# The second feed-forward product of a hybrid attention block, from fp32 to high and low fp32r parts

## The chip, the cores and the metric

The kernel runs on one core of one Trainium2 chip. The metric is the device time of one execution in microseconds (us), the median of the runs shown. Engines are named as in the profile: PE is TensorE, DVE VectorE, ACT ScalarE, POOL GpSimd, and SP the engine that issues the DMAs.

## The reference

The input x is 2 x 2048 x 128, fp32. Four blocks add to it, each on the layer norm of x: a self-attention with the scores of all 2048 tokens, a two-layer block `_L0_ffn_ref`, a value-weighting block, and `_L0_ffn_ref` again with the same weights. Cut to what matters here, one layer of `_L0_ffn_ref` is:

```python
HEADS, DIM_HEAD, WINDOW, HID = 8, 64, 64, 341
def _layer(x, wqkv, qs, ksc, wo, lg, lb, w1, b1, w2, b2):
    q, k, v = jnp.split(shift_token(x) @ wqkv, 3, axis=-1)
    q, k = l2norm(q) * qs, l2norm(k) * ksc
    q, k = rotary_xpos(q, k)                  # cosine and sine products, added
    x = x + local_attention(q, k, v) @ wo     # windows of 64, softmax over 128 keys
    h = layernorm(shift_token(x)) * lg + lb
    a, g = jnp.split(h @ w1 + b1, 2, axis=-1)
    return x + (a * gelu(g)) @ w2 + b2        # the second product: hidden 341 -> 128
```

## The kernel before

Activations lie transposed, 128 features on the partitions and tokens along the row. The program runs in five parts, closed off from each other by semaphores: load, self-attention, the layers (pass u = 0), the value weighting, and the layers again (u = 1). The change lies mainly in the layers, `layers_pe`, `layers_act`, `layers_dve`, `layers_pool` and `layers_sp`, one function for each engine.

A pass runs over 64 tiles of 128 tokens (two layers of 32) in 68 steps, as a software pipeline whose order is written out by hand: in step s PE takes the scores of tile s-3 (L827), takes off their maxima (L834), projects queries and keys of tile s (L199 to L201), turns the result of tile s-4 (L860), makes the values of tile s-2 (L199 to L201 again), projects out tile s-4 (L871), forms the maxima of tile s-2 (L796, L801) and gathers tile s-3 (L852). Every four tiles make a chunk C of 512 columns, whose feed-forward part is laid into later steps: `chunk_at(s, r)` gives the chunk for which s = 4C + r. The last chunk is worked in two halves, behind the last step, together with the two chunks before it. In a step s divisible by four PE also runs the second product of chunk (s - 16) / 4 (L914).

Products that need fp32 accuracy are mostly made by `halves` (L198): both operands are kept as a high fp32r part and a low fp32r remainder, and three fp32r products are added up. Only a few, the second product among them, take fp32 operands as they are; one such product of 512 columns shows as two matmul instructions.

A tile's way through the other engines, with the lines the prediction uses:

- ACT squares the projection (L1059), DVE sums the squares (L1259), ACT makes the reciprocal norm (L1064, L1066), DVE scales by it (L1266).
- The rotation: POOL multiplies by the sine (L1438, in `rope`), DVE by the cosine (L1276, both operands in SBUF), and POOL adds the two in two instructions (L1444, in the same `rope`). `rope(s - 1)` stands near the head of each step of POOL's list.
- In the next step ACT casts the sum to bf16 (L1072) and copies it to PSUM (L1079), DVE takes the remainder (L1283), and SP turns both by transposing DMAs (L706, L709).
- DVE reduces the maxima (L1295); ACT takes the exponentials (L1093), for which the gather and the values of the next tile wait; DVE divides (L1302, L1305), ACT copies the turned result (L1098), DVE adds the output projection (L1311).

The feed-forward of a chunk: ACT evicts the gate (L1137) and applies the gelu (L1143) between two table loads, DVE multiplies the linear half by it (L1329, `gated`) into three buffers `BL.hf` of 114, 114 and 113 rows, PE runs the second product, and DVE adds it in (L1339). Parts 0 and 1 are written in steps with s = 4C + 13, part 2 with s = 4C + 14, and the product runs with s = 4C + 16. In the second layer POOL also adds the finished chunk to the residual (L1470). POOL's L1456, L1460, L1449 and L1464 and ACT's L1105, L1110 and L1129 split other operands into parts.

In the load part SP also fetches w2, six DMAs behind some fifty others. In self-attention ACT and POOL split the projection weights from a staging buffer `BS.stage` (L507, L561), and POOL scales 16 rotation tables per layer (L554) between a load and a store of SP's.

Of the kernel before, what the change touches and what calls it, by code (L numbers as in the profile page):

```python
# [29 lines left out]
UNDER = 19616  # L30
# [20 lines left out]
def build(nc, a, out):  # L51
    ctx = ExitStack()
    with ctx:
        def sb(name, shape, dt=F32):
# [8 lines left out]
            "w_hi w_lo w_g w_c w_1h w_1l w_bm w_bb "  # L63
# [3 lines left out]
            "ff_cen ff_sq ff_var ff_ln ff_rs ff_nf nh_hi nh_lo ff_g ff_ev ff_ge ff_l ff_hf ff_m2 ff_out "  # L67
# [12 lines left out]
        w2 = sb("w2", [114, 2, 3, D])  # L80
# [28 lines left out]
        with x_scope:  # L109
# [22 lines left out]
            with ExitStack() as sc:  # L132
                BL = Names(sq=arena(sc, [NH * 2, DH]), qn=arena(sc, [NH * 2, DH]),
                           ta=[arena(sc, [NH * 2, DH]) for _ in range(2)], qh=arena(sc, [2 * NH * DH], BF16), ql=arena(sc, [2 * NH * DH], BF16),
                           tc=arena(sc, [NH * 2, DH]),
                           ss=arena(sc, [2, 32]), H=arena(sc, [2, 4, RQ * 128 + 64], BF16),
                           L=arena(sc, [2, 4, RQ * 128 + 64], BF16), mx=[arena(sc, [8], BF16) for _ in range(2)],
                           va=[arena(sc, [NH, DH + 1]) for _ in range(2)], vs=[arena(sc, [NH, DH + 1]) for _ in range(2)],
                           PT=[arena(sc, [2, 512]) for _ in range(2)], rc=[arena(sc, [2, 4, 1]) for _ in range(2)],
                           o=arena(sc, [2, 4, DH]), ot=arena(sc, [4, 128]),  # L140
                           tb=[arena(sc, [4 * DH]) for _ in range(4)], ysl=arena(sc, [CH]), ysf=arena(sc, [CH]),
                           hf=[arena(sc, [CH]) for _ in range(3)])
                rows4 = lambda ap: ap.rearrange("p a b c -> p (a b c)")
                BM = Names(sq=[BL.PT[0][:, 0, :], BL.PT[0][:, 1, :], BL.PT[1][:, 0, :]],
                           rs=[BL.PT[1][:, 1, :], rows4(BL.o), BL.ot.rearrange("p a b -> p (a b)")])
# [58 lines left out]
        def load_sp(e):  # L204
# [12 lines left out]
            for l in range(2):  # L217
                for i in range(3):
                    e.e.dma_start(w2[0:CW[i], l, i, :], a["L0_ffn_w2"][l, C0[i]:C0[i] + CW[i], :]).then_inc(S.ld_w2, 16)
# [189 lines left out]
        def self_attention_sp(e, stage):  # L409
# [23 lines left out]
            for l in range(2):  # L433
                e.wait_ge(S.w_lo, l)
                e.e.dma_start(BS.stage, a["L0_ffn_wqkv"][l]).then_inc(S.ld_attw, 16)
                e.e.dma_start(wo[:, l, :, :], a["L0_ffn_wo"][l].rearrange("(c p) d -> p c d", p=128)).then_inc(S.ld_attw, 16)
                if l == 0:
                    layer_turns(0)
                e.wait_ge(S.ld_attw, 32 * (l + 1))
            layer_turns(1)  # L440
            e.wait_ge(S.tr_st, 16 * 2 * NT)

# [43 lines left out]
        def self_attention_act(e, stage):  # L486
            others_ended(e, stage)
            for t in range(NTT):
# [15 lines left out]
                if t in (4, 12):  # L504
                    l = t // 8
                    e.wait_ge(S.ld_attw, 32 * (l + 1))
                    e.e.copy(wqh[:, l, :], BS.stage).then_inc(S.w_hi, 1)  # L507
            act_end(e)
# [38 lines left out]
        def self_attention_pool(e, stage):  # L547
# [19 lines left out]
            scale_turns(1)  # L567
            plain_pool(e, x1, 1, (0, 2))
# [34 lines left out]
        def product(p, i):  # L603

            if p < NC - 1:
                return BL.hf[i][0:CW[i], :]
# [5 lines left out]
        def fed(t, p):  # L612
            return t[:, 0, (2 + p % 2) * CH:(3 + p % 2) * CH] if p < NC - 1 else t[:, 0, cols(p)]

# [126 lines left out]
        def layers_pe(e, stage, u, k):  # L741
# [167 lines left out]
            def second(C, bank):  # L909
                l = layer_of(C)  # L910
                e.wait_ge(S.ld_w2, 16 * 6)
# [116 lines left out]
            if u == 1:  # L1028
                e.wait_ge(S.ff_ge, 3 * (NP * u + Z1) + 1)
# [13 lines left out]
        def layers_act(e, stage, u, k):  # L1043
# [114 lines left out]

            plain_act(e, x1, k, (4, 6) if u == 0 else (0, 2, 4, 6))
# [3 lines left out]
            for s in range(STEPS):  # L1163
# [50 lines left out]
            B, Z0, Z1 = NC - 2, NC - 1, NC  # L1214
            deviation(Z0, 1)
# [19 lines left out]
        def layers_dve(e, stage, u, k):  # L1235
# [84 lines left out]
            def gated(C, i, bank):  # L1320
# [4 lines left out]
                if C < NC - 1:  # L1325
                    e.wait_ge(S.ff_m2, NP * u + C)
# [68 lines left out]

            def split_normed(p):
# [20 lines left out]
            for i, bank in enumerate((2, 0, 5)):  # L1417
                gated(Z1, i, bank)
            add_second(B, 4)
            add_second(Z0, 7)  # L1420
# [6 lines left out]
        def layers_pool(e, stage, u, k):  # L1427
# [4 lines left out]
            def rope(i):  # L1432
# [6 lines left out]
                                  sin.to_broadcast([128, 2, NH, DH]), ALU.mult).then_inc(S.la_tc, 1)  # L1439
                e.wait_ge(S.la_ta, g + 1)  # L1440
# [24 lines left out]

            def add_residual(C):
# [6 lines left out]
            for s in range(STEPS):  # L1473
                if chunk_at(s, 11) is not None:
                    low_normed(chunk_at(s, 11))
                if 0 <= s - 1 < TS:
                    rope(s - 1)
# [7 lines left out]
                if s == STEPS - 2:  # L1485
                    low_for_feed_forward(NC - 1)
            add_residual(NC - 2)
            add_residual(NC - 1)
            if u == 0:
# [405 lines left out]
```

## Time and profile before

| | |
|---|---|
| median of 3 runs | 1556.6 us (1555.36 to 1556.81) |
| the profiled execution's own time | 1558.34 us |
| its span, first to last instruction | 1556.5 us |
| mean granted TensorE clock | 0.978 of full speed |
| bytes read from and written to HBM | 27.29 MB, 6.29 MB |

The span is what the views of the profile divide up; start times are microseconds from its beginning. A timeline row gives start, duration, engine, line, operation, operands and count, and in brackets the idle time before it and what ended that. Durations of consecutive instructions on one engine can overlap a little, since an instruction's end is recorded after the next has begun; what one of them costs its engine is then the distance of the starts. In the chain of waits such overlaps are taken out.

### The profile page before, as it was taken

Reading aid. Unit: us, or ns where it says so; the run is one execution under the profiler, and the core shown is the slowest. Engines: PE = TensorE matmul, PEld = TensorE weight load, DVE = VectorE, ACT = ScalarE, POOL = GpSimd, SP = SyncE. Lnnn points to the kernel's source line nnn. Section 1 sums busy time; section 2 is a strip of 40 time slices with the busy share of each in tenths; the row PEclk is TensorE's granted clock in tenths of the full one; section 3 lists DMA queues with packets and bytes.
Section 4 is the critical chain, followed back from the end, with each engine's and each line's share of the span. In section 5 each row is a group of like instructions: output and inputs, shape, how many; then the busy total and the mean of one; then the engine's idle time right before and its main releaser. Section 6 shows DMA issues by size and latency. Waiting matters only on the chain.

```text
span 1556.5 us, 46462 instructions
## 1 busy us (share of the span) xinstructions
PE 1438.8 (92%) x18975; PEld 1118.7 (72%) x18975; DVE 1290.2 (83%) x1692; ACT 1237.4 (79%) x1834; POOL 895.0 (57%) x626
## 2 busy tenths in 40 slices
PE   5999997899999999999998757899999999999998
PEld 3777874777777777777776554677777777777776
DVE  6778758888899888988985866889899998988984
ACT  4886867688888888888885757788888888888884
POOL 4333105576666666776762545676666666666761
PEclk9999999999999999999999878999999999999999
DMA  4312003576676666757550003666667566675562
GB/s 115 112 51 85 18 5 75 121 131 120 121 129 127 118 122 127 125 119 127 115 107 18 0 5 69 134 126 120 121 129 125 118 126 124 124 124 121 115 111 67
DMA packets 359855, 157.46 MB, mean 101 GB/s; under 512 B 299410, under 2 KB 335836, under 8 KB 359644
## 3 DMA queue, kind: packets, MB, share of 16 engines
q1 hardware_dynamic: 359644, 154.51, 49.7%
q8 instruction: 150, 2.46, 0.7%
q14 instruction: 61, 0.50, 0.1%
HBM read 27.29 MB, written 6.29 MB: 22 GB/s over the span
## 4 chain that ended last, share of the span: by engine, by line
PE 58%; DVE 20%; issue 6%; ACT 5%; SPq 5%; DMA 4%; POOL 2%; DVEq 0%; POOLq 0%; ACTq 0%
PE PS L199 8%; PE PS L201 7%; PE PS L200 7%; PE PS L852 6%; PE PS L914 5%; PE PS L871 5%; DMA t<-t 3%; PE PS L827 3%; PE PS L834 3%; DVE t L1276 3%; DVE t L1283 2%; DVE t L1259 2%; DVE t L1266 2%; PE PS L860 2%; SPq L706 2%
## 5 line engine op out<-in xcount | busy, mean ns | idle before, releaser
L1444 POOL TENSOR_TENSOR t<-t 128x512 f32<-128x512 f32 x256 | 321.1, 1275 | 189.7 <-DVE t L1276 189.4
L1438 POOL TENSOR_TENSOR t<-t 128x1024 f32<-128x1024 f32 x128 | 309.0, 2414 | 164.5 <-DVE t L1266 164.4
L1276 DVE TENSOR_TENSOR t<-t 128x1024 f32<-128x1024 f32 x128 | 206.9, 1617 | 0.1
L199 PE MATMUL PS<-wqh,HH 128*128 128x512 f32 x384 | 178.0, 464 | 15.8 <-DVE t L1266 9.5
L1259 DVE TENSOR_REDUCE t<-t 128x16 f32<-128x1024 f32 x128 | 154.7, 1209 | 31.4 <-ACT t L1059 31.4
L1295 DVE TENSOR_REDUCE t<-PS 128x8 bf16<-128x1024 f32 x128 | 156.1, 1219 | 20.4 <-PE PS L801 20.4
L1059 ACT ACTIVATE t<-PS 128x1024 f32<-128x1024 f32 x128 | 131.6, 1028 | 49.2 <-PE PS L201 49.1
L1283 DVE TENSOR_TENSOR t<-t,PS 128x1024 bf16<-128x1024 f32 x128 | 155.1, 1212 | 7.9 <-ACT PS L1079 7.7
L1093 ACT ACTIVATE t<-PS 128x1024 f32<-128x1024 f32 x128 | 131.6, 1028 | 36.0 <-PE PS L834 32.4
L1072 ACT CAST t<-t 128x1024 bf16<-128x1024 f32 x128 | 133.8, 1046 | 27.6 <-POOL t L1444 26.9
L1266 DVE SCALAR_TENSOR_TENSOR t<-t,PS 128x1024 f32<-128x1024 f32 x128 | 154.9, 1210 | 0.6 <-ACT t L1066 0.6
L852 PE MATMUL PS<-t 128*64 128x65 f32 x4096 | 147.5, 224 | 8.2 <-DVE t L1329 6.0
L201 PE MATMUL PS<-wqh,HL 128*128 128x512 f32 x384 | 153.2, 399 | 0.0
L200 PE MATMUL PS<-wql,HH 128*128 128x512 f32 x384 | 153.0, 398 | 0.0
L871 PEld LDWEIGHTS PS<-t,wo 128*128 128x128 f32 x1024 | 130.7, 191 | 30.2 <-issue 12.5
L1079 ACT CAST PS<-t 128x1024 f32<-128x1024 bf16 x128 | 130.2, 1017 | 25.7 <-DVE t L1295 15.6
L852 PEld LDWEIGHTS PS<-t 128*64 128x64 f32 x4096 | 129.8, 137 | 23.5 <-DVE t L1329 14.3
L871 PE MATMUL PS<-t,wo 128*128 128x128 f32 x1024 | 139.1, 279 | 4.2 <-ACT t L1098 4.0
L827 PEld LDWEIGHTS PS<-t 64*128 64x128 bf16 x6144 | 108.2, 95 | 14.2
L827 PE MATMUL PS<-t 64*128 64x64 bf16 x6144 | 111.3, 190 | 0.0
L525 DVE TENSOR_TENSOR t<-t 128x1024 fp32r<-128x1024 f32 x64 | 80.9, 1273 | 34.7 <-ACT t L500 34.5
L199 PEld LDWEIGHTS PS<-wqh,HH 128*128 128x128 f32 x384 | 73.6, 192 | 42.8 <-DVE t L1266 14.3
(242 smaller groups left out, 3400.9 us busy)
## 6 DMA issues: line engine op xcount, KB each, us to landing
t<-t SPq DMA_DIRECT2D x254, 130.0 KB, 2.4
t<-turns SPq DMA_DIRECT2D x128, 128.0 KB, 2.9
t<-yT SPq DMA_DIRECT2D x108, 128.0 KB
t<-t SPq DMA_TRANSPOSE x304, 3.4
t<-in_c_rope SPq DMA_DIRECT2D x32, 128.0 KB, 2.2
turns<-t SPq DMA_DIRECT2D x32, 128.0 KB, 2.1
t<-in_L_attn_a_x SPq DMA_DIRECT2D x4, 512.0 KB, 7.1
t<-yT SPq DMA_DIRECT2D x16, 127.8 KB
```

Of the source, the lines that this page charges most:

```text
L199: e.matmul(o, ah, bh, start=not more, stop=False, skip_group_check=True)
L200: e.matmul(o, ah, bl, start=False, stop=False, skip_group_check=True)
L201: return e.matmul(o, al, bh, start=False, stop=stop, skip_group_check=True)
L827: e.e.matmul(PS[:, 4 + s, 128 * c + 64 * w:128 * c + 64 * w + 64], kx[rows[s], 1, c, ks], qx[rows[s], 0, c, qs], start=False, stop=False, ...
L852: mm = e.e.matmul(PS[rows[w], 6 + h // 4, 65 * (h % 4):65 * (h % 4) + 65], BL.PT[i % 2][:, h % 2, qs], V[:, h, :], start=True, stop=True, ...
L871: mm = e.e.matmul(PS[:, 5, 0:128], wo[:, l, j, :], BL.ot[:, j, :], start=(j == 0), stop=(j == 3))
L1259: e.e.tensor_reduce(ss[:, 0:16], BL.sq, AX.X, ALU.add).then_inc(S.la_ss, 1)
L1266: e.e.scalar_tensor_tensor(BL.qn, ss[:, 16:32].rearrange("p (a o) -> p a o", o=1) .to_broadcast([128, 2 * NH, DH]), 1e12, PS[:, 0:2, :].re ...
L1276: e.e.tensor_tensor(BL.ta[i % 2].rearrange("p (x h) d -> p x h d", x=2), BL.qn.rearrange("p (x h) d -> p x h d", x=2), cos.to_broadcast([1 ...
L1283: o = e.e.tensor_tensor(BL.ql, BL.ta[i % 2].rearrange("p a b -> p (a b)"), PS[:, 2:4, :].rearrange("p a b -> p (a b)"), ALU.subtract)
L1438: e.e.tensor_tensor(BL.tc.rearrange("p (x h) d -> p x h d", x=2), BL.qn.rearrange("p (x h) d -> p x h d", x=2), sin.to_broadcast([128, 2, ...
L1444: e.e.tensor_tensor(tv[:, :, 32 * s:32 * s + 32], tv[:, :, 32 * s:32 * s + 32], BL.tc[:, :, 32 * (1 - s):32 * (1 - s) + 32], ALU.add).then ...
```

## The change

The weights w2 are kept as high and low fp32r parts. They are loaded during self-attention into the staging buffer once it is free, cast by ACT behind tiles 18 and 22, and subtracted by POOL behind the second layer's tables. The gated product is split too: ACT copies it to a high fp32r part (`high_hidden`) and POOL subtracts that to a low part (`low_hidden`), part 0 with s = 4C + 14, part 1 with 4C + 15, part 2 with 4C + 16. ACT's copy stands right behind the exponentials; POOL's `rope` is cut into `sine` and `turned_sums`, and the subtraction stands between them. The parts lie in unused halves of `HH` and `HL`. The second product is nine fp32r matmuls and waits for the low parts. The buffers for the product shrink from three to two, and `gated` waits for the low part of two products earlier. In a pass's end the order is written out anew, with the last two halves' low parts made by DVE.

```diff
-        w2 = sb("w2", [114, 2, 3, D])
+        w2h = sb("w2h", [114, 2, 3, D], F32R)
+        w2l = sb("w2l", [114, 2, 3, D], F32R)
...
-                           hf=[arena(sc, [CH]) for _ in range(3)])
+                           hf=[arena(sc, [CH]) for _ in range(2)])
...  load_sp
-            for l in range(2):
-                for i in range(3):
-                    e.e.dma_start(w2[0:CW[i], l, i, :], ...).then_inc(S.ld_w2, 16)
...  self_attention_sp, before layer_turns(1)
+            e.wait_ge(S.w_lo, 2)
+            for l in range(2):
+                for i in range(3):
+                    e.e.dma_start(raw_w2(l)[0:CW[i], i, :], ...).then_inc(S.ld_w2, 16)
...  self_attention_act, in the loop over tiles
+                if t in (18, 22):
+                    l = (t - 16) // 4
+                    e.wait_ge(S.ld_w2, 16 * 6)
+                    e.e.copy(w2h[:, l, 0:2, :], raw_w2(l)[0:114, 0:2, :])
+                    e.e.copy(w2h[0:CW[2], l, 2, :], raw_w2(l)[0:CW[2], 2, :]).then_inc(S.w_2h, 1)
...  product
-                return BL.hf[i][0:CW[i], :]
+                return BL.hf[(p + i) % 2][0:CW[i], :]
...  second, in layers_pe
-                    e.wait_ge(S.ff_hf, 3 * (NP * u + C) + i + 1)
-                    mm = e.e.matmul(PS[:, bank, wide(C)], w2[0:CW[i], l, i, :], product(C, i), start=i == 0, stop=i == 2)
+                    e.wait_ge(S.ff_lo, 3 * (NP * u + C) + i + 1)
+                    wd = slice(0, CW[i])
+                    mm = halves(e.e, PS[:, bank, wide(C)], w2h[wd, l, i, :], w2l[wd, l, i, :], hidden(HH, C, i), hidden(HL, C, i),
+                                more=i > 0, stop=i == 2)
...  layers_act
+            def high_hidden(C, i):
+                n = 3 * (NP * u + C) + i
+                e.wait_ge(S.ff_hf, n + 1)
+                e.wait_ge(S.ff_m2, NP * u + min(C, NC - 2))
+                e.e.copy(hidden(HH, C, i), product(C, i)).then_inc(S.ff_hi, 1)
...  layers_act, in a step, between exps(s - 3) and squares(s)
+                for i in range(3):
+                    if chunk_at(s, 14 + i) is not None:
+                        high_hidden(chunk_at(s, 14 + i), i)
...  layers_act, behind the last step
+            high_hidden(NC - 3, 2)
             deviation(Z0, 1)
...
             e.e.preload_act_table_set("natural_log_exp_and_others")
+            high_hidden(B, 0)
+            high_hidden(B, 1)
             deviation(Z1, 7)
             e.e.preload_act_table_set("gelu_and_others")
             for i, bank in enumerate((1, 6, 3)):
                 gelu_there(Z0, i, bank)
+            high_hidden(B, 2)
             for i, bank in enumerate((1, 6, 3)):
                 gelu_there(Z1, i, bank)
+            for i in range(3):
+                high_hidden(Z0, i)
+            for i in range(3):
+                high_hidden(Z1, i)
...  gated, in layers_dve
-                if C < NC - 1:
-                    e.wait_ge(S.ff_m2, NP * u + C)
+                if C < NC - 2 or C == NC - 2 and i < 2:
+                    e.wait_ge(S.ff_lo, n - 2 + 1)
...  layers_pool, in a step
-                    rope(s - 1)
+                    sine(s - 1)
+                for i in range(3):
+                    if chunk_at(s, 14 + i) is not None:
+                        low_hidden(chunk_at(s, 14 + i), i)
+                if 0 <= s - 1 < TS:
+                    turned_sums(s - 1)
```

## Rows read from the trace of the kernel before

**Rows 1.** The page, busy time of each engine.

```profile
PE 1438.8 (92%) x18975; PEld 1118.7 (72%) x18975; DVE 1290.2 (83%) x1692; ACT 1237.4 (79%) x1834; POOL 895.0 (57%) x626
```

**Rows 2.** Busy time by stretch: PE, PEld, DVE, ACT, POOL; PE clock, DMA share, GB/s.

```profile
420.00:500.00 80.00, 79.57 (x1251) 62.61 (x1245) 72.34 (x85) 69.32 (x101) 54.07 (x36) 1.00 0.67 124
```

**Rows 3.** Chain of waits, start and length: second products, and an fp32r product before one.

```profile
414.80 0.23 PE PS L201
...
415.02 2.62 PE PS L914 x6
...
450.58 2.62 PE PS L914 x6
...
665.04 2.61 PE PS L914 x6
...
700.91 2.63 PE PS L914 x6
```

**Rows 4.** Groups by line and shape: busy us, mean ns | idle before.

```profile
L1129 ACT CAST HH<-t 128x512 fp32r<-128x512 f32 x30 | 18.4, 615 | 0.4 <-DVE t L1318 0.4
...
L1460 POOL TENSOR_TENSOR HL<-t,HH 128x512 fp32r<-128x512 f32 x30 | 38.4, 1280 | 2.4
```

**Rows 5.** Timeline of POOL, step 3 of a first-layer period.

```profile
438.96 2.40 POOL L1438 TENSOR_TENSOR t<-t 128x1024 f32<-128x1024 f32 x1 [0.64 <-DVE t L1266]
442.53 2.52 POOL L1444 TENSOR_TENSOR t<-t 128x512 f32<-128x512 f32 x2 [1.16 <-DVE t L1276]
```

**Rows 6.** Timeline of DVE: the cosine product in three steps.

```profile
415.44 1.22 DVE L1276 TENSOR_TENSOR t<-t 128x1024 f32<-128x1024 f32 x1
...
440.77 1.67 DVE L1276 TENSOR_TENSOR t<-t 128x1024 f32<-128x1024 f32 x1
...
709.29 2.46 DVE L1276 TENSOR_TENSOR t<-t 128x1024 f32<-128x1024 f32 x1
```

**Rows 7.** Timelines of POOL and DVE, the second layer's weights in self-attention.

```profile
111.65 3.52 POOL L561 TENSOR_TENSOR wql<-t,wqh 128x1536 fp32r<-128x1536 f32 x1 [24.10 <-ACT wqh L507]
115.12 2.61 POOL L565 TENSOR_TENSOR t<-t,vec 128x682 f32<-128x682 f32 x2
...
111.75 3.50 DVE L535 TENSOR_SCALAR t<-t 128x128 f32<-128x128 f32 x1
...
121.54 0.29 DVE L535 TENSOR_SCALAR t<-t 128x128 f32<-128x128 f32 x1
```

**Rows 8.** Timeline of ACT: step 1 (first row), then step 3's end and step 0.

```profile
422.74 1.03 ACT L1093 ACTIVATE t<-PS 128x1024 f32<-128x1024 f32 x1
...
445.07 1.05 ACT L1072 CAST t<-t 128x1024 bf16<-128x1024 f32 x1 [0.42 <-POOL t L1444]
...
447.30 1.03 ACT L1093 ACTIVATE t<-PS 128x1024 f32<-128x1024 f32 x1
...
448.80 1.03 ACT L1059 ACTIVATE t<-PS 128x1024 f32<-128x1024 f32 x1 [0.47 <-PE PS L201]
```

**Rows 9.** Timelines of POOL and PE, a second-layer period.

```profile
707.02 1.29 POOL L1470 TENSOR_TENSOR x<-x,yT 128x512 f32<-128x512 f32 x1
708.25 2.41 POOL L1438 TENSOR_TENSOR t<-t 128x1024 f32<-128x1024 f32 x1
...
714.25 1.15 PE L852 MATMUL PS<-t 128*64 128x65 f32 x32 [0.51 <-DVE t L1329]
```

**Rows 10.** Timelines of PE and DVE, a first-layer period: values product; DVE's waits.

```profile
424.18 0.39 PE L199 MATMUL PS<-wqh,HH 128*128 128x512 f32 x1
...
427.87 0.29 DVE L1311 TENSOR_TENSOR yT<-PS,yT 128x128 f32<-128x128 f32 x1 [0.36 <-PE PS L871]
...
444.08 0.29 DVE L1311 TENSOR_TENSOR yT<-PS,yT 128x128 f32<-128x128 f32 x1 [0.51 <-PE PS L871]
```

**Rows 11.** Timeline of PE, the end of the first pass.

```profile
842.49 0.37 PE L199 MATMUL PS<-HH,w1h 128*114 128x256 f32 x1 [1.06 <-ACT t L1150]
```

**Rows 12.** Waits in total: us, times, longest; the exponentials of self-attention.

```profile
ACT t L495 <- PE PS L201: 30.7, 40, 7.4
```

More of the change, by code:

```diff
@@ L29 @@
 NC = 2 * NCH
-UNDER = 19616
+UNDER = 19104
 def Names(**kw):
@@ L62, in build @@
             "sa_tr sa_tok sa_sc sa_ex sa_hi sa_lo sa_z sa_n sa_pv sa_out "
-            "w_hi w_lo w_g w_c w_1h w_1l w_bm w_bb "
+            "w_hi w_lo w_g w_2h w_2l w_c w_1h w_1l w_bm w_bb "
             "tb_ld tr_ld tr_sc tr_st ys_l sl_hi sl_lo ys_f sf_hi sf_lo "
@@ L439, in self_attention_sp, with raw_w2 @@
                 e.wait_ge(S.ld_attw, 32 * (l + 1))
+            e.wait_ge(S.w_lo, 2)
+            for l in range(2):
+                for i in range(3):
+                    e.e.dma_start(raw_w2(l)[0:CW[i], i, :], a["L0_ffn_w2"][l, C0[i]:C0[i] + CW[i], :]).then_inc(S.ld_w2, 16)
             layer_turns(1)
             e.wait_ge(S.tr_st, 16 * 2 * NT)
+        def raw_w2(l):
+            return BS.stage[:, 384 * l:384 * l + 384].rearrange("p (i d) -> p i d", d=D)
         def self_attention_pe(e, stage):
@@ L567, in self_attention_pool @@
             scale_turns(1)
+            for l in range(2):
+                e.wait_ge(S.w_2h, l + 1)
+                e.e.tensor_tensor(w2l[:, l, 0:2, :], raw_w2(l)[0:114, 0:2, :], w2h[:, l, 0:2, :].bitcast(F32), ALU.subtract)
+                e.e.tensor_tensor(w2l[0:CW[2], l, 2, :], raw_w2(l)[0:CW[2], 2, :], w2h[0:CW[2], l, 2, :].bitcast(F32),
+                                  ALU.subtract).then_inc(S.w_2l, 1)
             plain_pool(e, x1, 1, (0, 2))
@@ L603, in product @@
         def product(p, i):
+            if p == NC - 2 and i == 2:
+                return BL.o.rearrange("p b h d -> p (b h d)")[0:CW[i], :]
             if p < NC - 1:
-                return BL.hf[i][0:CW[i], :]
+                return BL.hf[(p + i) % 2][0:CW[i], :]
             return BL.PT[p - NC + 1][0:CW[i], i // 2, i % 2 * CH // 2:(i % 2 + 1) * CH // 2]
@@ L613, in fed, with hidden @@
             return t[:, 0, (2 + p % 2) * CH:(3 + p % 2) * CH] if p < NC - 1 else t[:, 0, cols(p)]
+        def hidden(t, p, i):
+            if p < NC - 1:
+                return t[0:CW[i], 1, i * CH:(i + 1) * CH]
+            return t[0:CW[i], i // 2, (1, 3, 3)[i] * CH:((1, 3, 3)[i] + 1) * CH][:, cols(p)]
         def chunk_at(s, r):
@@ L1028, in layers_pe @@
             if u == 1:
-                e.wait_ge(S.ff_ge, 3 * (NP * u + Z1) + 1)
                 result(5, 1)
@@ L1394, in layers_dve, with low_hidden @@
                     result(3, 1)
+            def low_hidden(p, i):
+                e.wait_ge(S.ff_lo, 3 * (NP * u + NC - 1))
+                e.wait_ge(S.ff_hi, 3 * (NP * u + p) + i + 1)
+                e.e.tensor_tensor(hidden(HL, p, i), product(p, i), hidden(HH, p, i).bitcast(F32),
+                                  ALU.subtract).then_inc(S.ff_lo, 1)
             def split_normed(p):
@@ L1418, in layers_dve @@
                 gated(Z1, i, bank)
+            for i in range(3):
+                low_hidden(Z0, i)
             add_second(B, 4)
+            for i in range(3):
+                low_hidden(Z1, i)
             add_second(Z0, 7)
@@ L1430, in layers_pool, with sine @@
             hi = lambda i: TS * u + i
-            def rope(i):
+            def sine(i):
                 g = hi(i)
@@ L1439, in rope, with turned_sums @@
                                   sin.to_broadcast([128, 2, NH, DH]), ALU.mult).then_inc(S.la_tc, 1)
+            def turned_sums(i):
+                g = hi(i)
                 e.wait_ge(S.la_ta, g + 1)
@@ L1464, in low_normed, with low_hidden @@
                 e.e.tensor_tensor(fed(HL, C), BF.nf, fed(HH, C).bitcast(F32), ALU.subtract).then_inc(S.nh_lo, 1)
+            def low_hidden(C, i):
+                e.wait_ge(S.ff_hi, 3 * (NP * u + C) + i + 1)
+                e.e.tensor_tensor(hidden(HL, C, i), product(C, i), hidden(HH, C, i).bitcast(F32),
+                                  ALU.subtract).then_inc(S.ff_lo, 1)
             def add_residual(C):
@@ L1476, in layers_pool @@
                 if 0 <= s - 1 < TS:
-                    rope(s - 1)
+                    sine(s - 1)
+                for i in range(3):
+                    if chunk_at(s, 14 + i) is not None:
+                        low_hidden(chunk_at(s, 14 + i), i)
+                if 0 <= s - 1 < TS:
+                    turned_sums(s - 1)
                 if chunk_at(s, 8) is not None:
@@ L1486, in layers_pool @@
                     low_for_feed_forward(NC - 1)
+            low_hidden(NC - 3, 2)
             add_residual(NC - 2)
             add_residual(NC - 1)
+            for i in range(3):
+                low_hidden(NC - 2, i)
             if u == 0:
```

5 lines of the change are left out of this document (2 added, 3 removed).

## The prediction

> **What bounds the kernel now.** I read the page's totals first. TensorE (PE) leads with 92% of the span, VectorE (DVE) has 83%, ScalarE (ACT) 79%, GpSimd (POOL) 57% [rows 1]. Read as a list, that says: take work from PE, give it to POOL. Then I read the busy time by stretch. In the layers' steady state PE is busy 79.6 us of 80 at full clock, DVE 72.3, ACT 69.3, POOL 54.1 [rows 2]. So PE bounds this stretch, but DVE and ACT are within 15% of it, and which wait ends last has to be read step by step. The chain of waits gives the period, that is one 512-column chunk, four steps: 35.56 us in the first layer (415.02 to 450.58) and 35.87 in the second (665.04 to 700.91) [rows 3].
>
> I name the four steps by s modulo 4. Step 0 holds the second product. In it the copy of hidden part 2 is new; part 0's falls in step 2, part 1's in step 3.
>
> **What the change takes off PE.** The old product is 3 fp32 products, which are 6 instructions, 2.62 us [rows 3]. The new one is 9 fp32r instructions over the same 512 columns. The nearest row is one of the first product's kind, 0.23 us from start to start [rows 3]; 9 x 0.23 = 2.07, or 2.15 with a slower first. So 0.5 us goes from each period. There are 12 full periods in each of the two passes (s = 16 to 60), so the most that steady state can give is 24 x 0.5 = 12 us.
>
> **What it adds, and where it is hidden.** ACT gets three copies per chunk of about 0.51 us each (0.615 the instruction, overlapping the next by 0.1) and POOL three subtractions of 1.28 [rows 4]. On totals both fit: ACT 1.5 and POOL 3.8 us in a period in which ACT has over 4 and POOL over 11 idle. The POOL one is put between the sine product (L1438) and the rotary sums (L1444), where POOL stood idle 1.16 us in step 3 [rows 5]. That gap would cover it nearly whole, if it were free.
>
> It isn't. In the gap DVE runs the cosine product L1276, with two operands in SBUF. In step 3 L1276 starts at 440.77 and takes 1.67 us, ending 1.08 us after POOL's L1438 (438.96 + 2.40 = 441.36); in step 0, with POOL idle, the same instruction takes 1.22 [rows 5, 6]. In the second layer it begins under L1438 earlier still and takes 2.46, again ending 1.09 after it [rows 6, 9]. So it doesn't run beside POOL, it stands until POOL's instruction ends. The Trainium skill (SBUF — State Buffer, "SBUF: two separate sides") has this as an exclusive lock on the port pair that DVE and GpSimd share, held for a whole instruction, so that the loser waits; that rule speaks against this change. By it the sum is the one I make here, and if the two only slowed each other in part it would be the rival of the free gap.
>
> Who goes first at the boundary? While POOL ran L561 for 3.52 us and had L565 queued right behind it, DVE's L535 stood 3.50 us and was done at 115.25; alone it takes 0.29 [rows 7]. POOL's L565 shows as started at 115.12 but DVE got through first. I take that: DVE's waiting L1276 goes at the end of the sine, the new subtraction after it, then L1444. In steps 2 and 3 L1444 comes 1.27 us later. The other order is a rival.
>
> **Step 2.** The sums come 1.2 later; ACT's L1072 that needs them comes 0.9 later, since it was not waiting there, and DVE's L1283 in step 3 some 0.4. DVE itself is otherwise untouched in step 2, and step 3 still begins on time.
>
> **Step 3 into step 0.** Sums at 442.53 + 1.27, end 446.3. ACT's L1072 had waited 0.42 for exactly this [rows 8], so it moves the full 1.27, L1079 behind it, and the exponentials L1093 from 447.30 to about 448.55. Now the copy of part 2, 0.51. The squares L1059 had waited 0.47 for PE, which swallows most of that: 448.80 becomes 450.0, so +1.2 [rows 8]. From here to the exponentials of step 1 ACT has no other gap: bias, values, norms, table load, three gelus, two casts, table load. Those exponentials stood at 422.74, one period on 458.30, and come at 459.5, ending 460.55.
>
> **Step 1, first layer.** PE's values product waits for them. It stood at 424.18, so 459.74, with 0.35 in hand after the exponentials' end [rows 8, 10]; it now comes at 460.6, +0.86. PE arrives 0.5 earlier for its cheaper product and waits it away. Behind it in PE's order are the centring, a first product, maxima, output projection and gather. DVE's L1311 had waited 0.36 for that projection [rows 10], so DVE loses about 0.6 (some slack in PE's order comes off the 0.86), and from L1311 DVE runs without a gap through step 2 into step 3, where the loop closes. A period of the first layer grows by **0.6**.
>
> **Step 1, second layer.** Here step 0 of POOL ends with a residual sum L1470, and the next sine starts right behind it at 708.25, without a wait [rows 9]. DVE's norms wait for ACT's squares, so step 0's L1276 comes 1.2 later; the sums, L1456, L1460, L1470, the sine and DVE's L1276 of step 1 follow it back to back. PE's gather waits 0.51 for DVE's gated products behind that [rows 9], and DVE has no gap up to step 3. The 1.2 passes whole: a period grows by **1.2**.
>
> **Edges.** At each pass's end ACT does two new copies (1.0 us) ahead of the last deviation, and PE there was already waiting 1.06 for the gelus that follow [rows 11]; after the gelus come six copies of 256 columns, DVE subtractions, and PE's four products in this part save about 1.5 together (two of 512 columns at 0.5, two of 256 at half). I take +1 per pass; bounds -1 (the saving alone) to +3 (all copies on the path). In self-attention ACT gets four copies in two steps, together no wider than two and a half of the copies above, and POOL four subtractions; ACT's exponentials there wait 30.7 us for PE, 40 times [rows 12]. I take 0, bounds 0 and +1.3 for the copies with that cover gone. The six loads of w2 leave SP's list at the start and come back ahead of the second layer's 16 table loads, where SP's transposes have not begun and PE waits for no table: 0, and with that cover gone the six issues.
>
> **Sum.** 7 periods of the first layer x 0.6 + 5 of the second x 1.2 = 10.2 per pass, 20.4 for both, plus 2 for the ends: +22.4. The profiled execution took 1558.34, 1.7 over the median 1556.6 of the runs shown. 1558.3 + 22.4 = 1580.7 against that execution, 1.7 less against the median: 1579, and I say 1580. The unknowns within this case: if ACT's and PE's slacks are each 0.4 larger, 24 x 0.4 = 10 less; if the transposes that SP issues behind the later casts come late for the next scores, about as much more: 1568 to 1592.
>
> **Rivals.**
> *The gap is free* (not slower). L1276 and the new subtraction share the time from 441.36 to 442.53, so L1444 moves by 0.1 only. ACT's copy in step 0 then uses up the 0.47 and PE keeps its 0.5: 24 x 0.5 = 12, so 1545. It decides where POOL's idle time before L1444 goes to nothing while L1276 stays at 1.67. For it: POOL's 1.16 gap and PE's 99% [rows 2, 5]; against: 1.22 against 1.67 and 2.46 [rows 6].
> *POOL goes first.* The subtraction follows the sine at once and L1276 stands 1.27 longer in steps 2 and 3. DVE has no gap in step 2 and 0.51 in step 3 [rows 10], so 1.27 + 0.76 = 2.0 a period, 24 x 2.0 = 48, with the ends 50: 1607. For it: POOL's next instruction is ready at once, and I found one boundary of this kind only; against: that one [rows 7].
> *Slack swallows it.* The 0.5 from PE and waits that I count as closed (0.47, 0.42, 0.35, 0.36) cover the 1.27 + 0.51: within 3 us of 1557. Against: each of these waits is already spent in the steps above.
>
> **How the numbers follow.** Later sums with DVE first 0.52, POOL first 0.14, free gap 0.2, slack 0.1, and 0.04 for a worse end of a pass or queue, which is slower. The range 1546 to 1605 takes in the forecast's own 1568 to 1592, the near half of POOL-first, slack, and part of the free gap. A difference under 0.2%, about 3 us, can't be told from none. Faster by more: the free gap and a little of slack, 0.22; the same: 0.08; slower: 0.70.
>
> **What would show it.** Right: in steps 2 and 3 the order sine, L1276, subtraction, sums, the sums about 1.3 later after L1276 than now; ACT's L1072 waiting for them in most steps; exponentials of step 1 later against PE, PE waiting for ACT at the values product; PE's busy share down from 99%; the second layer's period grown by twice the first's. Wrong: periods near 35.1 and PE still without gaps, with L1444 starting within 0.2 us of where it does now after L1276.

## The result, and the profile after

The changed kernel takes 1576.79 us (median of 4 runs, 1575.96 to 1577.42), the kernel before beside it 1555.98: a ratio of 1.0131, 95% interval 1.0117 to 1.0145. That is 20.8 us slower. The profiled execution of the changed kernel has a span of 1575.4 us against 1556.5.

The page's totals, as [rows 1] has them for the kernel before:

```profile
PE 1444.4 (92%) x19077; PEld 1136.1 (72%) x19077; DVE 1302.1 (83%) x1704; ACT 1277.7 (81%) x1940; POOL 1061.0 (67%) x720
```

POOL gained 166 us (1061.0 - 895.0); the new subtraction alone shows 126.9 + 40.7. Groups of the changed kernel by line and shape (busy us, mean ns | idle before):

```profile
L1521 POOL TENSOR_TENSOR HL<-t,HH 114x512 fp32r<-114x512 f32 x60 | 126.9, 2117 | 27.2 <-ACT HH L1186 26.9
...
L1521 POOL TENSOR_TENSOR HL<-t,HH 113x512 fp32r<-113x512 f32 x30 | 40.7, 1357 | 10.0 <-ACT HH L1186 10.0
...
L1186 ACT CAST HH<-t 114x512 fp32r<-114x512 f32 x60 | 36.4, 610 | 0.0
```

The subtraction of 113 rows (part 2) has a mean of 1.36 us; those of 114 rows (parts 0 and 1) have as many columns and a mean of 2.12. The timelines of a second-layer period of the changed kernel show why: POOL, then DVE, then ACT, in steps 3 and 0 (the last POOL and DVE rows are of step 1):

```profile
730.04 2.41 POOL L1488 TENSOR_TENSOR t<-t 128x1024 f32<-128x1024 f32 x1
732.46 2.21 POOL L1521 TENSOR_TENSOR HL<-t,HH 114x512 fp32r<-114x512 f32 x1
734.64 2.50 POOL L1497 TENSOR_TENSOR t<-t 128x512 f32<-128x512 f32 x2
...
744.17 2.52 POOL L1497 TENSOR_TENSOR t<-t 128x512 f32<-128x512 f32 x2 [1.79 <-DVE t L1316]
...
748.56 1.29 POOL L1528 TENSOR_TENSOR x<-x,yT 128x512 f32<-128x512 f32 x1
749.81 2.40 POOL L1488 TENSOR_TENSOR t<-t 128x1024 f32<-128x1024 f32 x1
...
732.09 1.44 DVE L1316 TENSOR_TENSOR t<-t 128x1024 f32<-128x1024 f32 x1
...
735.71 0.29 DVE L1351 TENSOR_TENSOR yT<-PS,yT 128x128 f32<-128x128 f32 x1 [1.05 <-PE PS L893]
...
741.74 1.22 DVE L1299 TENSOR_REDUCE t<-t 128x16 f32<-128x1024 f32 x1 [1.12 <-ACT t L1082]
742.87 1.22 DVE L1316 TENSOR_TENSOR t<-t 128x1024 f32<-128x1024 f32 x1
...
750.34 2.96 DVE L1316 TENSOR_TENSOR t<-t 128x1024 f32<-128x1024 f32 x1
...
737.17 1.05 ACT L1095 CAST t<-t 128x1024 bf16<-128x1024 f32 x1 [1.21 <-POOL t L1497]
...
740.17 0.61 ACT L1186 CAST HH<-t 113x512 fp32r<-113x512 f32 x1
740.68 1.03 ACT L1082 ACTIVATE t<-PS 128x1024 f32<-128x1024 f32 x1
```

The same instructions one period of the kernel before:

```profile
725.14 2.40 POOL L1438 TENSOR_TENSOR t<-t 128x1024 f32<-128x1024 f32 x1 [0.60 <-DVE t L1266]
728.70 2.51 POOL L1444 TENSOR_TENSOR t<-t 128x512 f32<-128x512 f32 x2 [1.16 <-DVE t L1276]
...
731.24 1.05 ACT L1072 CAST t<-t 128x1024 bf16<-128x1024 f32 x1 [0.37 <-POOL t L1444]
...
735.02 1.03 ACT L1059 ACTIVATE t<-PS 128x1024 f32<-128x1024 f32 x1 [0.48 <-PE PS L201]
```

To read this, subtract. In the kernel before the sums start 3.56 us after the sine (728.70 - 725.14), in the changed one 4.60 us (734.64 - 730.04): the subtraction put them off by 1.04. It is so in every step 2 and 3 of the first pass's periods: 4.57 to 4.61 us from sine to sums, where the kernel before has 3.53 to 3.58. The order is the forecast one: the sine ends at 732.45, DVE's cosine product (L1316, 732.09 + 1.44) ends at 733.53, the subtraction at 734.67, the sums follow. So L1521 did not run for 2.21 us; it stood about 1.1 us behind the cosine and ran for about 1.1. ACT's cast of the sums, L1095, then waits 1.21 for the sums where it waited 0.37, and behind the exponentials the new copy of part 2 (740.17) uses up the 0.48 that the squares used to wait for PE. DVE's norms wait 1.12 for those squares. From DVE's cosine (742.87) POOL runs sums, two instructions for the fed piece, residual and sine back to back, and DVE's next cosine stands 2.96 us beside that sine. That is one loop, and in these rows neither PE nor the second product is in it.

Over the whole span, three groups of waits of the changed kernel, in us, times and longest:

```profile
ACT t L1095 <- POOL t L1497: 71.5, 96, 1.5
...
DVE yT L1351 <- PE PS L893: 47.3, 53, 3.3
...
PEld PS L200 <- ACT t L1121: 32.6, 56, 1.6
```

The first was 26.9 us (69 times) in the kernel before, the second 34.2, the third 7.7 (30 times).

**Where the 18.9 us of span went.** I mark each period by the start of DVE's sum that adds the second product (L1339 before, L1379 after). The changed kernel's first pass has its first mark, the last of the first layer and the last of the second at:

```profile
382.27 0.75 DVE L1379 SCALAR_TENSOR_TENSOR yT<-PS,vec,yT 128x512 f32<-128x512 f32 x1 [0.52 <-PE PS L202]
...
634.80 0.75 DVE L1379 SCALAR_TENSOR_TENSOR yT<-PS,vec,yT 128x512 f32<-128x512 f32 x1 [0.54 <-PE PS L202]
...
781.24 0.75 DVE L1379 SCALAR_TENSOR_TENSOR x<-PS,vec,x 128x512 f32<-128x512 f32 x1 [0.54 <-PE PS L202]
```

In the kernel before they start at 382.12, 631.83 and 775.33. The delay is 0.15 at the first, 5.91 at the last: 11 periods added 5.76. The second pass adds 5.78 in the same way. From the last of these to the last sum of a pass it is 79.52 us instead of 74.76 (+4.76) and 81.74 instead of 77.99 (+3.75), and the stretch between the passes is 1.30 shorter. 0.15 + 5.76 + 4.76 - 1.30 + 5.78 + 3.75 = 18.9. What shortened the stretch between the passes I did not look into.

The same marks for every kernel of this study, in us. First layer: mean of 6 periods; second: mean of 4; end: from the last mark to the pass's last sum. Pass 1 / pass 2.

| kernel | first layer | second layer | end |
|---|---|---|---|
| before | 35.67 / 35.59 | 35.88 / 35.98 | 74.76 / 77.99 |
| changed | 36.08 / 36.09 | 36.61 / 36.60 | 79.52 / 81.74 |
| pool_cut | 35.48 / 35.34 | 35.93 / 35.86 | 79.77 / 79.01 |
| act_cut | 35.70 / 35.64 | 36.18 / 36.20 | 78.92 / 79.83 |
| both_cut | 35.32 / 35.43 | 35.86 / 35.87 | 79.73 / 79.00 |
| sums_first | 35.83 / 35.79 | 36.37 / 36.34 | 79.01 / 81.27 |
| act_early | 35.87 / 35.83 | 36.39 / 36.40 | 78.43 / 81.33 |
| early | 35.41 / 35.34 | 35.86 / 35.90 | 77.86 / 80.81 |
| tail_only | 36.07 / 36.08 | 36.62 / 36.62 | 76.80 / 79.59 |
| early_tail | 35.37 / 35.30 | 35.88 / 35.86 | 75.17 / 79.05 |
| before_res | 35.73 / 35.67 | 35.63 / 35.71 | 76.20 / 77.74 |
| early_tail_res | 35.32 / 35.40 | 35.31 / 35.43 | 74.58 / 79.16 |

The first mark itself lies between 379.48 and 383.84 in these twelve executions, so a single span says less than a period does.

### The profile page after: what moved, and what is told of

Same layout as the page of the kernel before. It is cut to its first block, busy times and chain, and to the rows that moved or that the text cites. A ratio compares the mean times of both kernels' runs of the same rounds, so it can differ in the third digit from the quotient of the medians.

```text
span 1575.4 us, 46848 instructions
## 1 busy us (share of the span) xinstructions
PE 1444.4 (92%) x19077; PEld 1136.1 (72%) x19077; DVE 1302.1 (83%) x1704; ACT 1277.7 (81%) x1940; POOL 1061.0 (67%) x720
## 4 chain that ended last, share of the span: by engine, by line
PE 45%; DVE 16%; ACT 13%; POOL 10%; issue 10%; DMA 3%; SPq 2%; DVEq 0%; ACTq 0%; POOLq 0%
PE PS L200 8%; PE PS L202 6%; PE PS L201 6%; POOL t L1497 5%; PE PS L893 5%; POOL t L1488 4%; PE PS L874 3%; DVE t L1306 3%; ACT t L1095 2%; PE PS L849 2%; DMA t<-t 2%; ACT PS L1102 2%; DVE t L1316 2%; ACT t L1116 2%; DVE t L1335 2%
## 5 line engine op out<-in xcount | busy, mean ns | idle before, releaser
L1316 DVE TENSOR_TENSOR t<-t 128x1024 f32<-128x1024 f32 x128 | 206.1, 1610 | 0.1
L1521 POOL TENSOR_TENSOR HL<-t,HH 114x512 fp32r<-114x512 f32 (+1 forms) x90 | 167.6, 1864 | 37.2 <-ACT HH L1186 37.0
L1095 ACT CAST t<-t 128x1024 bf16<-128x1024 f32 x128 | 133.8, 1046 | 72.3 <-POOL t L1497 71.5
```

The costliest lines, as they stand in the source:

```text
L1316: e.e.tensor_tensor(BL.ta[i % 2].rearrange("p (x h) d -> p x h d", x=2), BL.qn.rearrange("p (x h) d -> p x h d", x=2), cos.to_broadcast([1 ...
L1521: e.e.tensor_tensor(hidden(HL, C, i), product(C, i), hidden(HH, C, i).bitcast(F32), ALU.subtract).then_inc(S.ff_lo, 1)
```

## Experiments

Theory at the start: POOL's subtraction, put off by DVE's cosine product, delays the sums and with them the step. Rival 1: ACT's copies are what costs. Rival 2: the product from parts itself, on PE.

**pool_cut, act_cut, both_cut: each half of the split cut to 16 columns.**

```diff
 def low_hidden(C, i):              # pool_cut
+    w = slice(0, 16 if C < NC - 3 else None)
-    ...(hidden(HL, C, i), product(C, i), hidden(HH, C, i).bitcast(F32), ...
+    ...(hidden(HL, C, i)[:, w], product(C, i)[:, w], hidden(HH, C, i).bitcast(F32)[:, w], ...
 def high_hidden(C, i):             # act_cut
+    w = slice(0, 16 if C < NC - 3 else None)
-    e.e.copy(hidden(HH, C, i), product(C, i)).then_inc(S.ff_hi, 1)
+    e.e.copy(hidden(HH, C, i)[:, w], product(C, i)[:, w]).then_inc(S.ff_hi, 1)
```

> The changed kernel with GpSimd's subtractions cut to 16 of 512 columns in all chunks but the last three of a pass (the low parts of the other columns are left out); ScalarE's copies stay whole. Theory: as with the sums first, 1551 to 1563 us. Rival 1 (ScalarE's copies): 1574 to 1578 us. Rival 2 (TensorE's product): 1574 to 1578 us.

> The changed kernel with ScalarE's copies of the products cut to 16 of 512 columns in all chunks but the last three of a pass (the high parts of the other columns are left out); GpSimd's subtractions stay whole. Theory: the subtractions still push the sums, 1568 to 1577 us; a gain of some us at most, since a copy of 0.5 us stands behind the late exponentials. Rival 1: 1551 to 1563 us. Rival 2: 1574 to 1578 us.

> Both cuts at once: copies and subtractions of 16 of 512 columns in all chunks but the last three of a pass (high and low parts of the other columns are left out). TensorE's product from parts is whole. Theory: what is left is TensorE's saving of about 0.5 us in up to 24 periods and the late ends of the passes, 1549 to 1560 us. Rival 1: the same as cutting ScalarE's copies alone. Rival 2 (the product from parts costs on TensorE): 1570 us or more.

Measured against the kernel before on the same chip: pool_cut 0.9989 (0.9978 to 1.0000; 1557.64 against 1558.35), act_cut 1.0034 (1.0021 to 1.0046; 1563.54), both_cut 0.9984 (0.9973 to 0.9995; 1556.24). Rival 2 falls: PE's product is whole in all three. Rival 1 alone falls by pool_cut, where ACT's copies are whole. But the theory falls in its simple form too, and act_cut is outside its 1568 to 1577. Cutting POOL's half takes back all of the loss, and cutting ACT's half, which the theory gave a gain of some us at most, takes back 15 of the 20. By the ratios the two cuts give 22 and 15 of a loss of 20, and both together 23: these can't be two separate prices. They fit two delays one behind the other in one loop, with a slack between. The rows above give the sizes: the sums come 1.04 late, which reaches the exponentials of step 0 as 0.84 (739.25 after and 733.51 before, 5.74 apart, where the sines of step 3 are 4.90 apart); the copy adds 0.51 behind them, and the squares had 0.48 in hand. Without the copy 0.84 - 0.48 is left, 0.36 a period of the second layer, and act_cut shows 0.30 and 0.22 (36.18 - 35.88, 36.20 - 35.98). Without the subtraction the copy alone fits into the 0.48, and pool_cut shows 0.05 or less.

both_cut also shows what a subtraction's duration is made of. POOL's timeline, steps 3, 0 and 1, where each subtraction has the same 16 columns:

```profile
726.81 1.21 POOL L1523 TENSOR_TENSOR HL<-t,HH 114x16 fp32r<-114x16 f32 x1
728.02 2.50 POOL L1498 TENSOR_TENSOR t<-t 128x512 f32<-128x512 f32 x2
...
734.99 0.23 POOL L1523 TENSOR_TENSOR HL<-t,HH 113x16 fp32r<-113x16 f32 x1
...
743.47 2.41 POOL L1489 TENSOR_TENSOR t<-t 128x1024 f32<-128x1024 f32 x1
```

In step 0, with no cosine under way, it takes 0.23; in step 3, where DVE's cosine is waiting at the end of the sine, 1.21. About 1 us of that is standing, and it costs nothing there, because the sums had to wait for the same cosine.

**sums_first: the subtractions of parts 0 and 1 behind the sums.** It is so in all chunks but the last three of a pass. So that DVE doesn't wait for the later subtractions, part 2's product goes into the buffer of the feed-forward's squares (`BF.sq`), and ACT's squares wait until it has been subtracted.

```diff
-    for i in range(3): (low_hidden at step 14 + i)
+    low_hidden of part 2 at step 16
     turned_sums(s - 1)
+    low_hidden of parts 0 and 1 at steps 14 and 15
```

> The changed kernel with GpSimd's two subtractions of parts 0 and 1 behind the rotary sums of their step instead of ahead of them (in all chunks but the last three of a pass); part 2 stays where it is. Theory (GpSimd's subtraction, drawn out by VectorE's cosine product, delays the sums, and these the whole step): the steady state of both passes comes back to the old period of 35.5 to 35.9 us or below it by up to the 0.5 us that TensorE saves, the ends of the passes stay 6 us late, so 1551 to 1563 us. Rival 1 (ScalarE's copies are what costs): they are all still there, 1574 to 1578 us. Rival 2 (the product from parts itself, on TensorE): 1574 to 1578 us.

Measured: 1.0067 (1.0051 to 1.0082; 1567.5 against 1558.35), half of the loss. Neither number was right. The sums were back in time, but the second layer kept 0.4 to 0.5 us a period. POOL and PE in step 3:

```profile
731.14 1.28 POOL L1525 TENSOR_TENSOR HL<-t,HH 114x512 fp32r<-114x512 f32 x1
732.38 1.27 POOL L1506 TENSOR_TENSOR HL<-t,HH 128x512 fp32r<-128x512 f32 x1
...
733.70 0.50 PE L200 MATMUL PS<-wqh,HH 128*128 128x512 f32 x1 [0.35 <-POOL HL L1506]
```

Now the subtraction stands ahead of L1506, the low part of the next attention piece, and PE waits for that: PE's weight loads wait for it 27 times, 14.3 us in all, where the kernel before has 3 times and 1.7. The wait had moved to the next customer in POOL's queue. The copies on ACT were also still there, but in step 0 the squares behind the copy (735.41) wait another 0.49 for PE, so the copy is not what makes them late in that step.

**act_early and early: the copies, then the subtractions too, at times when their engine stood idle.** In `early` ACT copies part i in step 13 + i, one step sooner; part 0 goes ahead of the logarithm of step 13, where ACT waited 1.06 us in the second layer and 0.29 in the first. POOL subtracts parts 0 and 1 behind the sums of steps 13 and 14. Nothing is left out, and no buffer is added. `act_early` has the copies alone.

```diff
 # ScalarE, both kernels
-    if chunk_at(s, 14 + i) is not None: high_hidden(chunk_at(s, 14 + i), i)      # i = 0, 1, 2
+    if chunk_at(s, 13 + i) is not None: high_hidden(chunk_at(s, 13 + i), i)      # i = 1, 2
...
+    if chunk_at(s, 13) is not None: high_hidden(chunk_at(s, 13), 0)
     rnorms(s)
 # GpSimd, early only
+    low_hidden of part 2 at step 16
     turned_sums(s - 1)
+    low_hidden of parts 0 and 1 at steps 13 and 14
```

> The changed kernel with ScalarE's copies one step earlier, as above, and GpSimd's subtractions where the change put them, between sine and sums. Theory as it now stands (two delays in series): about what cutting the copies gave, 1560 to 1566 us, since the copies no longer stand between the exponentials and the squares. Rival (the forecast's: the subtraction alone pushes the step, the copies only add to one wait): 1573 to 1578 us.

> The changed kernel, nothing left out, each step of the split moved to where its engine stood idle in the kernel before: ScalarE's copy of part i in step 13+i of its chunk instead of 14+i (part 0 ahead of the logarithm of step 13, where ScalarE waited 1.07 us for VectorE), GpSimd's subtractions of parts 0 and 1 behind the rotary sums of steps 13 and 14, that of part 2 left between sine and sums of step 16, where GpSimd waited 2.8 us. Theory as it now stands (subtractions that push the sums, and copies that stand behind the exponentials, lie one behind the other in the loop of a period, so each costs only while the other's delay is there too): the steady state comes to that of the kernel with both cut, 1553 to 1560 us, with the ends of the passes still some us late. Rival (any full-size subtraction on GpSimd costs, wherever it stands, by keeping VectorE off memory): as with the sums first, 1565 to 1570 us. Rival (any full-size copy on ScalarE costs 0.5 us a step, wherever it stands): 1570 to 1577 us.

Measured: act_early 1.0066 (1.0046 to 1.0086; 1567.5 against 1557.24), early 0.9989 (0.9976 to 1.0001; 1555.88). `early` is where the amended theory put it, and both its rivals fall: a full-size subtraction and a full-size copy cost nothing in steady state where the engine had time. `act_early` lies between its two numbers. Its second layer kept 0.4 to 0.5 us a period, by a second path that the first had hidden. PE's and DVE's timelines in step 3, ACT's in step 0:

```profile
733.44 0.49 PE L200 MATMUL PS<-HH,w1h 128*114 128x512 f32 x1 [0.27 <-ACT t L1121]
...
735.32 0.29 DVE L1352 TENSOR_TENSOR yT<-PS,yT 128x128 f32<-128x128 f32 x1 [1.05 <-PE PS L893]
...
740.05 1.03 ACT L1082 ACTIVATE t<-PS 128x1024 f32<-128x1024 f32 x1 [0.18 <-PE PS L202]
```

Step 2's late sums reach step 3's exponentials; behind these and the copy stands ACT's copy of the attention result (L1121), PE waits for it, and DVE waits 1.05 for PE's output projection instead of 0.55. In step 0 the squares, with no copy ahead of them, wait for the late PE. The changed kernel has the same waits of PE and DVE (733.84, and 735.71 above), but there the squares follow the copy without a wait. This path is read from the rows; no run has it alone.

**tail_only and early_tail: the ends of the passes.** There DVE splits the last two normed pieces of 256 columns. In the kernel before that took 0.29 and 0.42 us; in the changed one, DVE's, POOL's and PE's timeline at the end of the first pass:

```profile
842.02 1.43 DVE L1444 CAST HH<-t 128x256 fp32r<-128x256 f32 x1
843.49 1.40 DVE L1446 TENSOR_TENSOR HL<-t,HH 128x256 fp32r<-128x256 f32 x1
...
850.60 0.97 DVE L1444 CAST HH<-t 128x256 fp32r<-128x256 f32 x1
...
842.02 2.58 POOL L1528 TENSOR_TENSOR x<-x,yT 128x512 f32<-128x512 f32 x2
...
848.92 2.50 POOL L1521 TENSOR_TENSOR HL<-t,HH 114x512 fp32r<-114x512 f32 x2 [4.33 <-ACT HH L1186]
...
852.18 0.34 PE L200 MATMUL PS<-HH,w1h 128*114 128x256 f32 x1 [2.31 <-DVE HL L1446]
...
854.00 0.41 PE L200 MATMUL PS<-HH,w1h 128*114 128x256 f32 x1
854.21 0.41 PE L201 MATMUL PS<-HL,w1h 128*114 128x256 f32 x1
```

Each cast ends just behind POOL's instruction beside it (843.45 behind 842.02 + 1.29 = 843.31; 851.57 behind 851.42), and PE waits 2.31 for the second split. Before, this instruction of PE waited 1.06, for ACT [rows 11]. And behind the long wait the granted clock falls: from 853.3 to 855.3 it is 0.50, the 1.2 GHz level, and the products there start 0.21 apart instead of 0.12. The edit gives the three copies of chunk NC - 2 to DVE, behind its gated products, and lets POOL subtract that chunk only after DVE's last split:

```diff
 # ScalarE: high_hidden(B, 0..2) left out
 # VectorE, behind gated(B, 2, 0)
+    for i in range(3): high_hidden(B, i)
 # GpSimd
+    e.wait_ge(S.nh_lo, NP * u + NC + 1)
     for i in range(3): low_hidden(NC - 2, i)
```

> The changed kernel with that edit of the pass ends alone. Theory: the changed kernel less 2 to 6 us, 1571 to 1575 us. Rival (TensorE's instructions): 1576 to 1578 us.

> The same, and at the end of each pass the three copies of the chunk before the last pair go from ScalarE (ahead of the last deviation) to VectorE (behind its gated products), and GpSimd's subtractions of that chunk start only when VectorE has split the last normed piece. Theory: the 3 to 5 us by which the ends were late (VectorE's 128x256 split at 1.0 to 1.4 us beside GpSimd instead of 0.3 to 0.4, and 1.14 us of copies ahead of the deviation) mostly go: 2 to 8 us below the kernel without this edit, 1547 to 1556 us. Rival (the ends are late because TensorE has more instructions there): the same as without the edit, within 1 us.

Measured: tail_only 1.0097 (1.0078 to 1.0117; 1572.39 against 1557.24), about 5 us below the changed kernel; early_tail 0.9973 (0.9962 to 0.9985; 1553.38), 2.5 below `early` by the medians, with intervals that overlap. The ends in the table say it more sharply: 79.52 to 76.80 and 81.74 to 79.59 with the edit alone, 77.86 to 75.17 and 80.81 to 79.05 on top of the early copies. early_tail's rows at the same place:

```profile
834.07 0.29 DVE L1449 CAST HH<-t 128x256 fp32r<-128x256 f32 x1
...
840.67 0.29 DVE L1449 CAST HH<-t 128x256 fp32r<-128x256 f32 x1
...
841.85 0.37 PE L200 MATMUL PS<-HH,w1h 128*114 128x256 f32 x1 [1.06 <-ACT t L1173]
...
842.67 0.28 PE L200 MATMUL PS<-HH,w1h 128*113 128x256 f32 x1
842.79 0.27 PE L201 MATMUL PS<-HL,w1h 128*113 128x256 f32 x1
```

Both casts are back at 0.29, PE waits the 1.06 of before again, and the granted clock stays at 1.00 (841.8 to 844.2). TensorE's instructions are the same in both kernels, so the rival that it merely has more of them falls. But nine of them ran at half clock in the changed kernel, which by the starts is some 0.8 us of PE (9 x 0.09), an estimate, and DVE's last gated products waited 0.15 and 0.16 for them. The edit has two halves (copies to DVE, subtraction later), and no run has one alone, nor the clock apart from the wait.

**before_res and early_tail_res: why PE's saving didn't show in the second layer.** PE's second product itself takes 2.19 us from its start to the next product's in the changed kernel and 2.13 in early, where it took 2.62. pool_cut, both_cut and early have the first layer 0.16 to 0.35 us below the kernel before, and the second layer at 35.86 to 35.93, within 0.12 of where it was. In that layer PE's gather in step 1 waits for DVE's gated product, which stands behind the long cosine: 0.51 us in the kernel before [rows 9], 0.75 in early, so there a part of the saving is waited away. If the loop goes from POOL's unbroken run to that cosine, as read above, POOL's residual sum is in it, and can be moved to a step where POOL waits 2.4 us:

```diff
-    if chunk_at(s, 12) is not None and chunk_at(s, 12) >= NCH:
-        add_residual(chunk_at(s, 12))
+    if chunk_at(s, 13) is not None and chunk_at(s, 13) >= NCH:
+        add_residual(chunk_at(s, 13))
```

> The kernel before with one move: GpSimd's residual sum one step later, in step 13 of its chunk, where GpSimd waits 2.4 us for VectorE, instead of step 12, where it stands between the rotary sums and the sine. Theory (the second layer's loop goes through GpSimd's unbroken run of rotary sums, split of the fed piece, residual, sine, and then VectorE's cosine product that stands beside that sine, and not through TensorE's second product): the period of the second layer falls from 35.87 us to the first layer's 35.55 us, 10 periods by 0.3 us, 1552 to 1555 us where the kernel before has 1556 to 1558 us. Rival (TensorE is what sets the second layer's period too): no change, 1556 to 1558 us.

> The kernel with the early copies and the mended pass ends, and the same move of the residual sum. Theory: the second layer now shows TensorE's saving as the first does (35.55 us less 0.3 us), 10 periods by 0.6 us below the same kernel without the move: 1546 to 1550 us. Rival (the saving on TensorE is hidden by something else in the second layer): as without the move, 1552 to 1555 us.

Measured: before_res 0.9994 (0.9982 to 1.0006; 1557.73 against 1558.23), early_tail_res 0.9936 (0.9920 to 0.9953; 1548.7). For the kernel before, the time is the rival's (no change, 1556 to 1558) and not the theory's 1552 to 1555, but it can't decide: its second layer did fall by 0.25 and 0.27, to the level of its first layer (35.63 and 35.71), but 10 periods by 0.25 are 2.5 us, and the interval reaches from 2.8 us below to 0.9 above. Its first pass's end is also 1.44 longer than in the kernel before (76.20), for which I have no reason. With the early copies the second layer falls to 35.31 and 35.43, so there PE's saving shows once the residual sum is out of the way. POOL's and DVE's rows where the cosine stood 2.96:

```profile
737.36 1.28 POOL L1520 TENSOR_TENSOR HL<-t,HH 128x512 fp32r<-128x512 f32 x1
738.59 2.40 POOL L1495 TENSOR_TENSOR t<-t 128x1024 f32<-128x1024 f32 x1
...
740.39 1.68 DVE L1314 TENSOR_TENSOR t<-t 128x1024 f32<-128x1024 f32 x1
```

The cosine takes 1.68 there instead of 2.96, and the gather's wait for the gated product is gone from the second layer, in before_res too. early_tail_res is faster than both kernels of this case, by 9.5 us than the one before on the same chip, and at 0.9936 where the changed one is at 1.0131.

## Why the prediction was right, and where its sizes were off

The sign and the mechanism of steady state held: slower, by a subtraction that goes into a gap of POOL's that wasn't free. 1580 was forecast, 1576.8 measured. Point by point:

- **Who goes first.** DVE's cosine, as argued from [rows 7]. In steps 2 and 3 the order is sine, cosine, subtraction, sums. POOL-first falls, and so does the free gap: the sums start 1.04 us later after the sine.
- **What the two engines do to each other.** A subtraction of 16 columns takes 0.23 us alone and 1.21 beside the cosine, a DVE cast 0.29 alone and 1.43 beside POOL. The Trainium skill (SBUF — State Buffer, "SBUF: two separate sides") says that a VectorE instruction and a GpSimd instruction exclude one another on a shared port pair, which the one that starts first holds for its whole length, where the former is in a 2-port mode, or has two SBUF inputs and the latter reads SBUF. The trace agrees for the cosine, which has two such inputs (1.21 against 0.23); whether the cast runs in such a mode no view here shows.
- **Second layer, +1.2 a period: mis-sized, 0.73 and 0.62** (36.61 - 35.88, 36.60 - 35.98; in the second pass one of the four periods before is 36.30, the others 35.87 or 35.88). The loop is the one forecast (sums, exponentials, copy, squares, norms, cosine, POOL's unbroken run, sine, cosine). But the sums came 1.04 late, not 1.27, and the exponentials had some 0.2 in hand ahead of them. 0.84 + 0.51 - 0.48 is 0.87; the squares came 0.76 late and the period of the first pass grew by 0.73.
- **First layer, +0.6 a period: mis-sized, 0.41 to 0.50** (36.08 - 35.67, 36.09 - 35.59). PE does wait for ACT at the values product, but less than forecast (its weight load at 424.97 waits 0.43), and DVE's L1351 in step 1 then waits 0.55 instead of 0.36. A second wait is new, which the prediction's "DVE itself is otherwise untouched in step 2, and step 3 still begins on time" left out: step 3's L1351 waits 1.05 instead of 0.51, through ACT's copy of the result and PE's output projection. DVE's rows of the changed kernel, beside [rows 10]:

```profile
428.78 0.29 DVE L1351 TENSOR_TENSOR yT<-PS,yT 128x128 f32<-128x128 f32 x1 [0.55 <-PE PS L893]
...
445.47 0.29 DVE L1351 TENSOR_TENSOR yT<-PS,yT 128x128 f32<-128x128 f32 x1 [1.05 <-PE PS L893]
```

- **Second layer by twice the first's.** It is 0.73 against 0.41 in the first pass and 0.62 against 0.50 in the second, a factor of 1.8 and 1.2: the order right, the factor too high.
- **PE's 0.5 us a period.** The size nearly held (2.62 to 2.19, so 0.43), and so did the forecast that it is waited away; PE's busy share, forecast to fall, hardly did (79.15 of 80 us in the stretch of [rows 2], from 79.57). But "the most that steady state can give is 24 x 0.5 = 12 us" took for granted that PE sets both periods. In the second layer it doesn't: with every delay of the change gone that layer stood at 35.86 to 35.93 until the residual sum was moved.
- **Edges, +1 a pass: mis-sized.** The growth from the last mark to the end is 4.76 and 3.75, of which the period behind the last mark, the twelfth, is 1.06 and 1.23 (35.32 to 36.38, 35.15 to 36.38): so 3.7 and 2.5 a pass, over and under the upper bound of 3. This is the step with the wrong cost: the copies ahead of the deviation were priced; DVE's split standing beside POOL's late residual sums and subtractions, 1.43 and 1.40 for 0.29 and 0.42, was not, though the same rule had been used for the cosine a few lines above. Nor was the clock that falls behind the wait this makes.
- **Self-attention and SP's loads, 0.** The first mark is 0.15 later, which agrees; but that mark lies up to 4.4 us apart between executions, so this only says that nothing large came.

So 18 us were forecast for 22 periods and 11.5 came, 4.4 for the two ends with a period each and 8.5 came, and the stretch between the passes gave 1.3 back. The total is near because two errors in size pulled opposite ways, and that is luck.

## What to carry to other kernels

Before work is put into another engine's idle time, ask why that time is idle: a gap of POOL's that ends when DVE's two-operand product ends was time in which the new subtraction stood too (16 columns took 1.21 us in it, 0.23 outside). Here, moving the same copies and subtractions one step turned 1.3% slower into no difference, with the ends mended and one residual sum moved into 0.6% faster. And before counting a saving on the busiest engine, follow the loop of each stage once round: in the second layer it went through POOL, DVE, ACT and PE's other products, and not through the instructions that were made cheaper.

## What the runs showed of the hardware

- With POOL's next instruction queued and ready and DVE's two-operand product waiting, DVE got through between them in each of the periods read here: in steps 1 to 3 of the first pass the cosine ends 1.07 to 1.10 us after the sine, with the subtraction queued behind the sine or not.
- An instruction of POOL's that meets such a wait is shown as running: 16 columns at 1.21 us, 512 columns at 2.21, against 0.23 and 1.28 to 1.30 where DVE had no such product under way. The mean of a group that mixes both tells neither.
- DVE's cast of one operand, 128x256 from fp32 to fp32r, stands beside POOL as its two-operand products do: 0.29 alone, 0.97 and 1.43 beside POOL.
- TensorE's granted clock fell to 0.50 (the 1.2 GHz level) within 1.3 us behind the 2.3 us wait at the end of the first pass in all seven kernels that have that wait, and behind the 1.9 us wait of the second pass in four of them; in the five without these waits no such fall shows at that place.
